# A message-passing kernel on one core: node rows laid 49 to a partition, loaded in two wide halves on two queues

### What is the reference?

```python
h = jnp.maximum(_layernorm(x, axis=-1), 0.0)
msg = jax.nn.relu(h[src] + edge_attr)
aggr = jax.ops.segment_sum(msg, dst, num_segments=6250)
y = jax.nn.relu((h + aggr) @ W1 + b1) @ W2 + b2
return x + h + jax.nn.relu(y)
```

### What was edited?

Partition p now holds the 49 node rows 49p to 49p+48, the layout that the table has. x arrives in two halves by columns (25 and 24 node rows to a partition), each as a transfer of partitions 0 to 126 and one of the last partition: the first half is issued by SyncE after the indices of two groups, the second by ScalarE behind the destinations. h is stored in the same two halves, and the table is made from h in SBUF, with no read back. Only three groups take their rows from x; the others wait for h in HBM. TensorE's choice serves from the 7th group on instead of the 9th. VectorE works up the destinations ahead of the statistics. x + h goes to HBM and back once, to come into the layout of the output blocks.

```diff
@@ -50,7 +50,10 @@
     PEELED = NG - ROUNDS * NS
     assert 1 < PEELED <= NS
     FR = 2
-    FG = FR * NS
+    FG = 6
+    NX = 3
+    late = [-(-(FG - s) // NS) for s in range(NS)]
...
-    AJ = 3
+    AJ = 8
...
+    KL = N - (P - 1) * TK
+    assert TA < KL <= TK
...
-    x_main = x[0:NM, :].rearrange("(j p t) d -> p j (t d)", p=P, t=BC)
+    x_rows = x[0:(P - 1) * TK, :].rearrange("(p k) d -> p (k d)", k=TK)
+    x_end = x[(P - 1) * TK:N, :].rearrange("(o k) d -> o (k d)", o=1)
...
-        h_rows_main = h_rows[0:NM, :].rearrange("(j p t) d -> p j (t d)", p=P, t=BC)
-
-
-        xm = sb("xm", [P, NJ, BC * D])
+        xh_rows = nc.dram_tensor("xh_rows", (P * TK, D), F32, kind="Internal").ap()
+        xh_table = xh_rows.rearrange("(p k) d -> p (k d)", k=TK)
+        xh_main = xh_rows[0:NM, :].rearrange("(j p t) d -> p j (t d)", p=P, t=BC)
+
+
+        xk = sb("xk", [P, TK * D])
+        hk = sb("hk", [P, TK * D])
+
+        xm = xk[:, 0:NC * D].rearrange("p (j c) -> p j c", j=NJ)
+        hm = hk[:, 0:NC * D].rearrange("p (j c) -> p j c", j=NJ)
         xt = sb("xt", [P, D])
-        hm = sb("hm", [P, NJ, BC * D])
...
-        HB = 2
-        NH = NJ // HB
-        hcopy_steps = NH + 1
+        HB = 4
+        hsteps = [(k, min(k + HB, TK)) for k in range(0, TK, HB)]
+        NH = len(hsteps)
+
+        def landed(s, rnd):
+
+            if isinstance(rnd, int) and rnd < late[s]:
+                return 16 * EG * (rnd + 1)
+            return 16 * late[s] + 16 * PG * (rnd + 1)
...
-            for s in range(NS):
+            for s in range(2):
                 load_idx(s, s, FIRST)
-            for k in range(2):
-                half = slice(k * NJ // 2, (k + 1) * NJ // 2)
-                sp.dma_start(xm[:, half, :], x_main[:, half, :]).then_inc(half_in[k], 16)
-            sp.wait_ge(xt_zeroed, 1)
-            sp.dma_start(xt[0:NT, :], x[NM:N, :]).then_inc(tail_in, 16)
+            sp.dma_start(xk[0:P - 1, 0:TA * D], x_rows[:, 0:TA * D]).then_inc(half_in[0], 16)
+            sp.dma_start(xk[P - 1:P, 0:TA * D], x_end[:, 0:TA * D]).then_inc(half_in[0], 16)
+            for s in range(2, NS):
+                load_idx(s, s, FIRST)
...
-            for k in range(2):
-                half = slice(k * NJ // 2, (k + 1) * NJ // 2)
-                sp.wait_ge(h_done, k + 1)
-                sp.dma_start(h_rows_main[:, half, :], hm[:, half, :]).then_inc(h_stored, 16)
-            sp.dma_start(h_rows[NM:NM + P, :], ht[:, :]).then_inc(h_stored, 16)
-            sp.wait_ge(h_stored, 48)
-            sp.dma_start(h_wave[:, 0:TA * D], h_table[:, 0:TA * D]).then_inc(wave_in, 16)
-
-            for s in range(NS):
-                load_group(NS + s, s, 1)
-                if s == NS - 1:
-                    sp.wait_ge(wave_lo, 1)
-                    sp.dma_start(h_wave[:, 0:(TK - TA) * D], h_table[:, TA * D:TK * D]).then_inc(wave_in, 16)
-            with sp.Fori(2, LAG + 1) as i:
+            for b, (k0, k1) in enumerate(batches):
+                sp.wait_ge(h_done, b + 1)
+                sp.dma_start(h_table[:, k0 * D:k1 * D], hk[:, k0 * D:k1 * D]).then_inc(h_stored, 16)
+
+            for g in range(NS, (FR + 1) * NS):
+                load_group(g, g % NS, g // NS)
+
+            sp.wait_ge(xh_done, 1)
+            sp.dma_start(xh_table, xk[:, :]).then_inc(xh_stored, 16)
+            sp.wait_ge(xh_stored, 16)
+            sp.dma_start(xm, xh_main).then_inc(xh_in, 16)
+            sp.dma_start(xt[0:NT, :], xh_rows[NM:N, :]).then_inc(xh_in, 16)
+            with sp.Fori(FR + 1, LAG + 1) as i:
...
-            for s in range(NS):
-                pool.wait_ge(idx_in[s], 2 * 16)
+            for s in range(NX):
+                pool.wait_ge(idx_in[s], 16)
+                pool.wait_ge(idx_last[s], 16)
                 for j in range(EG):
                     nc.gpsimd.indirect_dma_start(
                         out=hsrc[s][:, j * D:(j + 1) * D], out_offset=None, in_=x,
                         in_offset=bass.IndirectOffsetOnAxis(ap=idx[s][:, j:j + 1], axis=0),
                     ).then_inc(gathered[s], 16)
-            pool.wait_ge(h_stored, 48)
-            pool.wait_ge(edges_in, 6 * 16)
-            nc.gpsimd.indirect_dma_start(
-                out=t_hsrc[:, :], out_offset=None, in_=h_rows,
-                in_offset=bass.IndirectOffsetOnAxis(ap=tail_src[:, 0:1], axis=0),
-            ).then_inc(t_gathered, 16)
-            for s in range(NS):
-                pool.wait_ge(idx_in[s], 4 * 16)
-                gather(idx[s], hsrc[s], gathered[s], range(EG))
-            with pool.Fori((2 * FR + 1) * 16, (ROUNDS + FR + 1) * 16, 16) as arrived:
+            pool.wait_ge(h_stored, 32)
+            pool.wait_ge(tail_in, 32)
+            for g in range(NX, FR * NS):
+                s, rnd = g % NS, g // NS
+                pool.wait_ge(idx_in[s], 16 * (rnd + 1))
+                if g < FG:
+                    pool.wait_ge(idx_last[s], 16 * (rnd + 1))
+                gather(idx[s], hsrc[s], gathered[s], range(EG if g < FG else PG))
+                if g == NX:
+                    nc.gpsimd.indirect_dma_start(
+                        out=t_hsrc[:, :], out_offset=None, in_=h_rows,
+                        in_offset=bass.IndirectOffsetOnAxis(ap=tail_src[:, 0:1], axis=0),
+                    ).then_inc(t_gathered, 16)
+            with pool.Fori(16 * (FR + 1), 16 * (ROUNDS + 1), 16) as arrived:
...
         @block.scalar
         def _(act):
             act.dma_start(dst_row[0:NF, :], dst_main).then_inc(edges_in, 16)
-            act.dma_start(tail_src[:, :], src[E1:E].rearrange("(e o) -> e o", o=1)).then_inc(edges_in, 16)
-            act.dma_start(tail_dst[:, :], dst[E1:E].rearrange("(o e) -> o e", o=1)).then_inc(edges_in, 16)
-
             part_row = dst_row[NF:NG, 0:GPE].rearrange("g (p j) -> g p j", j=PG)
             act.dma_start(part_row[:, :, 0:RT], dst_part).then_inc(edges_in, 16)
             act.dma_start(part_row[:, :, RT:PG], dst_part[:, :, 0:PG - RT],
                           allow_slow_non_contiguous=True).then_inc(edges_in, 16)
             act.dma_start(dst_row[NF:NG, GPE:GE], dst[E1 - P:E1].rearrange("(o e) -> o e", o=1)).then_inc(edges_in, 16)
+            act.wait_ge(x_padded, 1)
+            act.dma_start(xk[0:P - 1, TA * D:TK * D], x_rows[:, TA * D:TK * D]).then_inc(half_in[1], 16)
+            act.dma_start(xk[P - 1:P, TA * D:KL * D], x_end[:, TA * D:KL * D]).then_inc(half_in[1], 16)
+            act.dma_start(tail_src[:, :], src[E1:E].rearrange("(e o) -> e o", o=1)).then_inc(tail_in, 16)
+            act.dma_start(tail_dst[:, :], dst[E1:E].rearrange("(o e) -> o e", o=1)).then_inc(tail_in, 16)
 
...
+            for b, (k0, k1) in enumerate(batches):
+                act.wait_ge(var_done, b + 1)
+                nc.scalar.activation(rstd[:, k0:k1], var[:, k0:k1], ACT.Sqrt, bias=eps[:, 0:1]).then_inc(std_done, 1)
+            for b, (k0, k1) in enumerate(batches):
+
+                act.wait_ge(scale_ready, b + 1)
+                for k in range(k1 - AJ, k1):
+                    nc.scalar.activation(hk[:, k * D:(k + 1) * D], xk[:, k * D:(k + 1) * D], ACT.Relu,
+                                         bias=shift[:, k:k + 1], scale=rstd[:, k:k + 1])
+                act.wait_ge(scaled, b + 1)
+                rest = slice(k0 * D, (k1 - AJ) * D)
+                nc.scalar.activation(hk[:, rest], hk[:, rest], ACT.Relu).then_inc(h_done, 1)
...
-            def wave(b):
+            def high_part(b):
                 k0, k1 = batches[b]
-                return h_wave[:, 0:(k1 - k0) * D].rearrange("p (k d) -> p k d", d=D), slice(k0, k1)
-
-            def high_part(b):
-                act.wait_ge(wave_in, 16 * (b + 1))
-                h, cols = wave(b)
-                nc.scalar.copy(table[:, cols, 0, :], h).then_inc(wave_hi, 1)
+                act.wait_ge(h_done, b + 1)
+                nc.scalar.copy(table[:, k0:k1, 0, :], hk[:, k0 * D:k1 * D].rearrange("p (k d) -> p k d", d=D)
+                               ).then_inc(wave_hi, 1)
...
+            high_part(0)
+            std_of_rows(0)
+            for j in range(NH // 2):
+                copy_h(j)
+            relu(0, FIRST)
+            std_of_rows(1)
+            for j in range(NH // 2, NH):
+                copy_h(j)
             relu(1, FIRST)
+            high_part(1)
             std_of_rows(2)
+            middle_part(0)
             relu(2, FIRST)
-            high_part(0)
-            std_of_rows(3)
             relu(3, FIRST)
-            middle_part(0)
+            middle_part(1)
             act.wait_ge(t_summed, 1)
...
+            dve.wait_ge(edges_in, 64)
             then(nc.vector.tensor_copy(dstf[:, :], dst_row[:, :]))
             nc.vector.tensor_reduce(base[:, :], dstf[:, :], AX.X, ALU.min)
-            nc.vector.tensor_reduce(tail_base[:, :], tail_dstf[:, :], AX.X, ALU.min)
-            nc.vector.tensor_reduce(tail_top[:, :], tail_dstf[:, :], AX.X, ALU.max)
```

(173 more changed lines are left out.)

### What did one profiled run look like?

One profiled execution on the slowest core, in us unless ns is written; L12 is line 12 of the kernel. 1 busy time (PEld: TensorE's weight loads), 2 busy tenths in 40 slices (PEclk: granted clock), 3 DMA queues, 4 the chain that ended last, 5 costly groups with the idle time before them and its releaser, 6 DMA issues.

```text
span 982.8 us, 18159 instructions
## 1 busy us (share of the span) xinstructions
PE 802.7 (82%) x6525; PEld 651.8 (66%) x6525; DVE 678.5 (69%) x998; ACT 132.7 (14%) x172; POOL 730.6 (74%) x746
## 2 busy tenths in 40 slices
PE   0053587998898898898899889889889889888984
PEld 0043475776787777677777777677777778777773
DVE  0977767677676777767767767677676776777761
ACT  3333210110111111110110111011110111101111
POOL 5748778777777777777777777777777777777773
PEclk9995697998999999999999999999999999999995
DMA  4634343333433433334334343433343343334321
GB/s 134 180 116 125 91 94 72 94 98 86 108 83 98 99 97 85 97 93 99 83 93 97 91 100 85 100 99 86 89 99 96 96 88 93 99 90 107 81 71 33
DMA packets 94415, 93.92 MB, mean 96 GB/s; under 512 B 47463, under 2 KB 69096, under 8 KB 94143
## 3 DMA queue, kind: packets, MB, share of 16 engines
q1 hardware_dynamic: 70430, 57.12, 21.0%
q0 software_dynamic: 23552, 36.18, 17.7%
q10 hardware_dynamic: 416, 0.43, 0.1%
HBM read 88.84 MB, written 4.81 MB: 95 GB/s over the span
## 4 chain that ended last, share of the span: by engine, by line
POOL 68%; issue 25%; DVE 3%; DMA 3%; PE 1%; POOLq 1%; SPq 0%; ACT 0%; DVEq 0%
POOL hsrc L410 68%; DMA xm<-x 2%; DVE stats L643 1%; DVE hm L634 0%; DVE hm L632 0%; DMA hsrc<-h_rows,idx 0%; POOLq L433 0%; DMA idx<-src 0%; SPq L283 0%; PE tr_ps L1008 0%; SPq L285 0%; PE tr_ps L943 0%; POOLq L93 0%; DVE e_stats L696 0%; PE win_ps L960 0%
## 5 line engine op out<-in xcount | busy, mean ns | idle before, releaser
L410 POOL DMA_INDIRECT hsrc<-h_rows,idx x703 | 694.1, 987 | 223.4 <-issue 214.1
L989 PE MATMUL row_ps<-table,choose 128*128 128x288 bf16 x4655 | 620.2, 296 | 83.8 <-DVE choose L722 83.5
L989 PEld LDWEIGHTS row_ps<-table,choose 128*128 128x128 bf16 x4655 | 465.1, 101 | 221.8 <-DVE choose L722 83.6
L722 DVE TENSOR_TENSOR choose<-col_ids,const_ps 128x3200 bf16<-128x3200 bf16 (+1 forms) x190 | 333.2, 1785 | 28.9 <-PE row_ps L989 23.1
L762 DVE TENSOR_TENSOR msg<-msg,hsrc 128x768 f32<-128x768 f32 x99 | 95.4, 963 | 185.2 <-DMA hsrc<-h_rows,idx 184.9
L960 PE MATMUL win_ps<-pick,msg 128*96 128x80 f32 x1660 | 165.8, 255 | 37.6 <-ACT msg L499 35.0
L499 ACT ACTIVATE msg<-msg 128x768 f32<-128x768 f32 x103 | 86.8, 843 | 769.4 <-DVE msg L762 761.7
L960 PEld LDWEIGHTS win_ps<-pick,msg 128*96 128x96 f32 x1660 | 160.4, 172 | 45.2 <-issue 38.1
L730 DVE TENSOR_TENSOR pick<-const_ps,relT 128x640 f32<-128x640 f32 x104 | 85.6, 823 | 3.3 <-DVE xt L835 0.3
L420 POOL DMA_INDIRECT hsrc<-x,idx x32 | 34.2, 1068 | 15.1 <-issue 9.5
L739 DVE TENSOR_REDUCE hsrc<-row_ps 128x96 f32<-128x288 f32 x95 | 42.8, 450 | 0.1
(11 more groups left out here) (107 smaller groups left out, 129.9 us busy)
## 6 DMA issues: line engine op xcount, KB each, us to landing
msg<-edge_attr SPq DMA_DIRECT2D x103, 336.0 KB
hsrc<-h_rows,idx POOLq DMA_INDIRECT x703, 2.5
src_all<-src SPq DMA_DIRECT2D x95, 64.0 KB, 3.0
msg<-edge_attr SPq DMA_DIRECT2D x103, 48.0 KB
xm<-x SPq DMA_DIRECT2D x2, 1152.0 KB, 22.5
h_rows<-hm SPq DMA_DIRECT2D x2, 1152.0 KB, 4.8
out<-hm SPq DMA_DIRECT2D x24, 96.0 KB
idx<-src SPq DMA_DIRECT2D x103, 3.5 KB, 1.6
```

The source lines that it names most:

```text
L410: nc.gpsimd.indirect_dma_start(out=hsrc_s[:, j * D:(j + 1) * D], out_offset=None, in_=h_rows, in_offset=bass.IndirectOffsetOnAxis(ap=idx_s ...
L722: nc.vector.tensor_tensor(choose[:, k0:k1, :], col_ids[:, k0:k1, :], src_ps.unsqueeze(1).broadcast_to([P, k1 - k0, P]), ALU.is_equal).then ...
L989: last = nc.tensor.matmul(row_ps[s % 2][:, 0:PARTS * D], choose[:, k, :], table[:, k, :, :].rearrange("p c d -> p (c d)"), start=(k == 0), ...
```

### How fast was the old version?

| | before |
|---|---|
| median of the timed runs | 979.52 us |
| profiled execution, its own time | 984.62 us |
| span of the profile | 982.8 us |
| GpSimd (POOL) busy | 730.6 us, 74% |
| TensorE busy | 802.7 us, 82% |
| VectorE busy | 678.5 us, 69% |
| ScalarE busy | 132.7 us, 14% |
| the chain that ended last, by engine | POOL 68%, issue 25%, DVE 3%, DMA 3%, PE 1% |
| DMA over the span | 93.92 MB, mean 96 GB/s |

### What was predicted before the run?

GpSimd's gathers were taken as the bound: h stored near 138 us against 62.03 is 76 us later, plus 9 us for 7 more gathers, +85 us. Forecast 1065 us, range 1040 to 1085.

### Did it help?

New time over old: 1.0851, so slower.

| | before | after |
|---|---|---|
| median of the timed runs | 981.18 us (four runs) | 1066.38 us (1063.78 to 1066.62) |
| ratio to before | 1 | 1.0851 (95% interval 1.0826 to 1.0876) |
| profiled execution, its own span | 982.8 us | 1064.5 us |
| GpSimd busy | 730.6 us | 723.9 us |
| TensorE / VectorE busy | 802.7 / 678.5 us | 809.1 / 684.0 us |

The account below looks back on a forecast made before the run.

Parts of the forecast that it names:

- GpSimd's fetches as the limit: GpSimd's stream of gathers sets the end: 710 remain behind the store of h, 1.29 us each.
- The store of h: End of the start-up: second half of x near 117 us plus 20.8 us puts the store near 138 us.
- The reading that carried it: Profile before, load of destinations: 103 rows kept their queue at 6.3%, exactly one engine of 16, while x hardly moved.
- The step from 103 to 127: Loads of x: 127, like 103, is divisible by no engine count up to 16, so both run on that same engine.
- The size of the term: Loads at the start: 1.22 + 1.17 MB of x and 0.42 MB of destinations at 26 GB/s take 108 us.
- The few microseconds: Loads at the start: a few us for that engine's share of gathers, before the second half lands near 117 us.
- the case in which x is spread: Strongest opposing case: 127-row loads use all engines, x in by 25 us, time 977 us; no separate chance given.
- The step that was wrong there: Within the 977 us case: h stored near 51 us, GpSimd resuming 11 us earlier with 9 us more to issue.

### Why was the prediction right?

The forecast was 1065 us, 85 us slower, because the new loads of x would run on one DMA engine and everything that GpSimd fetches from h stands behind them. Measured: 1066.4 us, ratio 1.0851 (1.0826 to 1.0876).

**Main cause.** Both halves of x became transfers of 127 rows, and such a transfer runs on one of the 16 DMA engines: from 30 to 40 us the queues of x and of the destinations together held 6.3% of the 16 engines, at 26 GB/s, where x cut into 112, 15 and 1 rows held 93%. x arrived at 116.8 us instead of 30.5 or earlier. This is shown from both sides. In the kernel after, the same bytes in the same order and on the same queues, cut into 112, 15 and 1 rows, took 1002.8 us, where the kernel before takes 987.4, ratio 1.0149: 7.0 of the 8.5% were the 127 rows. In the kernel before, x loaded as 127 rows and 1, with nothing else of the change, took 1083.8 us against 987.4.

**What set the end.** I had GpSimd's fetches as the limit: 710 of them behind the store of h at 1.29 us each, and 12.5 us of tail. The trace after has exactly 710, from 136.2 to 1052.0 us, 1.29 us each, and 12.5 us of tail. The store of h was forecast near 138 us and GpSimd's wait for it ended at 136.2: 74 us later than the 62.0 us at which the stream of fetches began before, with 7 more fetches, 7.6 us, behind it. So the delay at the start came through whole: nothing behind it could give it back, since GpSimd issues without a gap before and after the change.

**The reading that carried it.** Before the change, from 10 to 20 us, the queue with the 103 rows of destinations stood at 6.3% of 16 engines, one sixteenth, at 0.21 MB in 10 us, while the 128-row loads of x moved 0.02 MB. A transfer held to one engine shows so in the profile of an already tuned kernel. The step from 103 to 127, that the count of rows and its divisors matter, had no trace behind it at that time. It held: x in 127 rows alone moved at 23 GB/s, and its second half came at 125.8 us in the kernel before; 122 rows, twice 61, brought the second half at 71.8 us, forecast 72 for two engines; with 112 rows x was in before VectorE turned to it at 37 us. The Trainium skill, "DMA: Bandwidth & Descriptors", section "Why a DMA increments its semaphore by 16 and not by 1", has the rule as the largest number up to 16 that divides the slowest dimension on both sides. The runs agree: one sixteenth of the 16 engines at 103 rows (6.3%) and about that at 127 (6.9%), the time of two engines at 122 (71.8 us), and 93% of the sixteen at 112.

**The size of the term.** 2.81 MB at 26 GB/s, 108 us, plus a start of 5 us and a few for the engine's share of other transfers, gave 117 us; the second half was there at 116.8. The few microseconds were a guess. From there to the store it took 19.4 us and not 20.8, and the 7 fetches took 7.6 us and not 9. That these small misses leave the total within 1.4 us of the measured median, in runs of the kernel before that spread over 7 us, is in part luck; the mechanism and the size of the load are not.

**What the forecast of the rest had too simple.** I put the case in which x is spread at 977 us against 979.5: h stored near 51 us as before, GpSimd going over to h 11 us earlier, 7 more fetches to issue. With x spread and nothing else altered the kernel was 1.5% slower than the one before. The step that was wrong there is that h would be stored near 51 us: in the new order VectorE waits for the destinations first, they still ran on one engine, and they landed at 33.2 us; h was stored at 61.5. In the kernel before their queue had gone quiet by about 24 us, so the new order alone would have cost little: 24 us and the 28.3 us from the destinations to the store make 52 (my estimate). It cost 10 us because they came 9 us later as well. I take this to be the larger packets of x and the edge loads on the same engine; that was not tested apart. A further 11 us are in the 710 fetches, which took 926.6 us here instead of 915.8. The kernel before took 6 us more on this chip, and the rest is open. With the destinations cut into 96 and 7 rows as well, they were there at 10.2 us, and the kernel took 980.4 us, ratio 0.9921 (0.9895 to 0.9946). So this second one-engine load, which the old order had hidden behind the wait for x, was worth another 2.3 points: 7.0 for x and 2.3 for the destinations, less the 0.8 by which the change with both loads spread is faster than the kernel before, are the 8.5%. By the fetches alone it should have been a little more: GpSimd goes over to h at 40.7 us instead of 62.0, with 7.6 us more to issue, which is 14 us, and 9 were measured. How much of that the kernel before would also gain from spread destinations was not tried, so the 0.8% isn't the worth of the new layout alone.

**Off the path.** The indices of the third group, a few kilobytes behind x in SyncE's queue, let GpSimd wait 65.4 us. This cost nothing by itself, since h was not stored until 136.2 us in any case.

### What carries over to other kernels?

Count the rows of a transfer before you admire its packets: a layout that leaves 127 rows and a remainder puts megabytes on one engine, 23 to 26 GB/s, where the same x in 112 rows held 93% of all sixteen. In the profile, look for a queue whose share of the 16 engines stands at 6%, one sixteenth, while the total rate is near 25 GB/s, and at what is queued behind it. Two queues can share that one engine, so add their shares. And when an order is turned round, look at what the old order had hidden: here a slow load of 0.42 MB that nothing had waited for became the first thing waited for.

### What did the runs show of the hardware that I had not expected?

- A transfer on one engine held up the issue of later ones: after the change SyncE's queue needed 36.61 us for the instruction behind the first half of x (3.43 to 40.04 us), and ScalarE's queue 71.94 us for the one behind the second half, so ScalarE's first computation started at 88 us. With 127 rows in the kernel before the same instruction took 65.25 us; with x as 112, 15 and 1 rows it took 0.23 us on SyncE's queue and 0.67 us on ScalarE's.
- Packet size made little difference on the one engine: 768-byte packets ran at 23 GB/s (1.52 MB in 65 us), packets of 9600 and 4096 bytes together at 26 GB/s (0.18 and 0.08 MB in 10 us).
- What shares the one engine delays a small transfer: the same 412 KB of destinations were in at 10.2, 33.2 and 50.1 us, as they were spread over the engines, on one engine beside spread loads of x, and on one engine beside the 127-row loads of x. In the kernel before, on one engine beside 768-byte packets of x, their queue was quiet from about 24 us.
